# Graph attention and a product-key FFN on one core: VectorE's sums of a visit taken two visits later, after the next exponential's input

### What does this kernel compute?

```python
xl = (x @ Wl).reshape(n, H, D)
xr = (x @ Wr).reshape(n, H, D)
msg = xl[src] + xr[dst]
act = jnp.where(msg > 0, msg, NEG_SLOPE * msg)
e = jnp.einsum('ehd,hd->eh', act, att)
m = jax.ops.segment_max(e, dst, num_segments=n)
p = jnp.exp(e - m[dst])
denom = jax.ops.segment_sum(p, dst, num_segments=n)
alpha = p / (denom[dst] + 1e-16)
out = jax.ops.segment_sum(alpha[..., None] * xl[src], dst, num_segments=n)
```

### What does the change do?

VectorE's `dve_sums` leaves the end of a step, where it took the visit `before`, and stands between the exponents' input and the weights, where it takes the visit `prior`, one further back. The step gets one more argument for it. The exponents now stand ahead of the loads of registers. A turn's list of visits is shifted, so that a turn has objects for visits `4i` to `4i+7`, and a step is taken out of the loop at its start.

```diff
-            def turn(i, n):
-                at = [Visit(u, U * i + u, i) for u in range(U)]
-                at += [Visit(u, U * i + U + u, i + 1) for u in range(n)]
-                at += [None] * (2 if n == 0 else 0)
-                for u in range(U if n else U - 1):
-                    both(at[u + 1], at[u], at[u + 2], at[u + 3])
-                return at[U - 1]
-
-            front(Visit(0, 0, 0), Visit(1, 1, 0), Visit(2, 2, 0))
+            def visit(i, k):
+                return Visit(k % U, U * i + k, i + k // U)
+
+            def turn(i, end=False):
+                v = [visit(i, k) for k in range(U if end else 2 * U)] + [None] * U
+                for k in range(U - 2 if end else U):
+                    both(v[k + 2], v[k + 1], v[k], v[k + 3], v[k + 4])
+                return v
+
+            v = [visit(0, k) for k in range(U)]
+            front(v[0], v[1], v[2])
+            both(v[1], v[0], None, v[2], v[3])
             with eng.Fori(0, later) as i:
-                turn(i, 3)
-            last(turn(later, 0))
+                turn(i)
+            v = turn(later, True)
+            last(v[U - 1], v[U - 2])
...
-            def dve_both(at, before, after, then):
-                for x in (before, at):
-                    if x.w is None:
+            def dve_both(at, before, prior, after, then):
+                dve_exponents(before.v)
+                for x in (prior, at):
+                    if x is not None and x.w is None:
                         x.load_window(dve)
-                dve_exponents(before.v)
                 if then is not None:
                     dve_entry(then)
+                if prior is not None:
+                    dve_sums(prior)
                 dve_weigh(before.u, before.v, 0)
                 dve_weigh(before.u, before.v, 1)
                 if then is not None:
@@ -1030,10 +1036,10 @@
                 dve_maxima(at)
                 if after is not None:
                     dve_mask(after.u)
-                dve_sums(before)
-
-            def dve_last(at):
+
+            def dve_last(at, prior):
                 dve_exponents(at.v)
+                dve_sums(prior)
                 dve_weigh(at.u, at.v, 0)
                 dve_weigh(at.u, at.v, 1)
                 dve_sums(at)
```

More of the change, by code:

```diff
@@ L446, in sp_front @@
                     .then_inc(drow_in, 16)
-            run_visits(sp, lambda at, after, then: sp_front(at), lambda at, before, after, then: sp_front(at), lambda at: None)
+            run_visits(sp, lambda at, after, then: sp_front(at), lambda at, before, prior, after, then: sp_front(at), lambda at, prior: None)
             phase(sp, 2)
@@ L516, in pool_front @@
                                                 bass.IndirectOffsetOnAxis(ap=idx[u][:, t:t + 1], axis=0)).then_inc(g_in[u][b], 16)
-            run_visits(pool, lambda at, after, then: pool_front(at), lambda at, before, after, then: pool_front(at), lambda at: None)
+            run_visits(pool, lambda at, after, then: pool_front(at), lambda at, before, prior, after, then: pool_front(at), lambda at, prior: None)
             phase(pool, 2)
@@ L614, in act_front, with act_both @@
                 act_edge_hots(at)
-            def act_both(at, before, after, then):
+            def act_both(at, before, prior, after, then):
                 act_scores(at.par, at.v)
@@ L624, in act_both, with act_last @@
                 act_edge_hots(at)
-            def act_last(at):
+            def act_last(at, prior):
                 act_factor(at.par, at.v)
@@ L1394, in pe_front, with pe_both @@
                 pe_rows_and_messages(at, after)
-            def pe_both(at, before, after, then):
+            def pe_both(at, before, prior, after, then):
                 pe_scores(at.v)
@@ L1400, in pe_both, with pe_last @@
                 pe_sums(before.par, before.v)
-            def pe_last(at):
+            def pe_last(at, prior):
                 pe_exponents(at)
```

### What did one profiled run look like?

The page is one execution under the profiler, slowest core; times in us unless marked ns, Lnnn a source line. Parts: engine busy times, 40 slices in busy tenths (PEclk is TensorE's granted clock), DMA queues, the critical chain, the costliest instruction groups (busy, mean ns, idle before and its releaser), DMA issues.

```text
span 1724.7 us, 26316 instructions
## 1 busy us (share of the span) xinstructions
PE 1543.2 (89%) x8285; PEld 1026.5 (60%) x8329; DVE 1221.3 (71%) x3387; ACT 588.1 (34%) x1156; POOL 448.0 (26%) x467
## 2 busy tenths in 40 slices
PE   2947898989888898878799999989999999999997
PEld 1633555555555555544678777765666666667673
DVE  6664787778777777766367777678686767677773
ACT  0105777778777777742211211101110000000000
POOL 0008777777777777400000000000000000000000
PEclk9978999999999999989899999999999999999999
DMA  5015433344334443231100001321122121110121
GB/s 194 0 50 148 132 111 111 111 119 124 113 112 115 117 114 111 75 131 64 50 28 14 27 14 62 125 104 56 41 90 90 41 90 46 36 51 32 55 101 46
DMA packets 51846, 140.09 MB, mean 81 GB/s; under 512 B 14492, under 2 KB 18076, under 8 KB 51808
## 3 DMA queue, kind: packets, MB, share of 16 engines
q0 software_dynamic: 21120, 63.66, 13.3%
q1 hardware_dynamic: 30688, 75.95, 12.4%
HBM read 127.22 MB, written 12.35 MB: 81 GB/s over the span
## 4 chain that ended last, share of the span: by engine, by line
PE 50%; DVE 3%; PEld 1%; issue 1%; ACT 1%; DVEq 0%; PEldq 0%; DMA 0%; ACTq 0%; SPq 0%
PE ps L1509 15%; PE ps L1491 14%; PE ps L1454 12%; PE ps L1476 3%; PE ps L1426 2%; PE ps L1463 1%; PE ps L1500 1%; DVE arena L1197 1%; DVE arena L1205 1%; PEld ps L1491 1%; PE ps L1435 1%; PEld ps L1476 0%; ACT arena L643 0%; DVE xs L1063 0%; DVE xs L1223 0%
## 5 line engine op out<-in xcount | busy, mean ns | idle before, releaser
L1509 PE MATMUL ps<-slot,arena 128*128 128x512 f32 x480 | 213.0, 602 | 5.6 <-DVE arena L1217 3.2
L1491 PE MATMUL ps<-arena,slot 128*128 (+1 forms) x960 | 211.4, 381 | 2.9 <-ACT arena L694 2.9
L586 ACT ACTIVATE arena<-ps 128x512 bf16<-128x512 f32 x352 | 189.9, 592 | 46.2 <-PE ps L1351 46.0
L515 POOL DMA_INDIRECT arena<-xl_rows,arena x176 | 188.7, 1072 | 46.7 <-issue 41.5
L515 POOL DMA_INDIRECT slot<-xl_rows,arena x176 | 187.5, 1065 | 46.7 <-issue 40.8
L1491 PEld LDWEIGHTS ps<-arena,slot 128*128 128x128 f32 x960 | 182.5, 191 | 28.3 <-issue 3.7
L1197 DVE SCALAR_TENSOR_TENSOR arena<-arena 128x128 f32<-128x128 f32 x640 | 171.5, 346 | 12.1 <-DMA arena<-comp_rows 8.2
L1375 PE MATMUL ps<-arena 128*128 128x260 f32 x704 | 170.3, 394 | 2.4 <-DVE arena L981 2.4
L1509 PEld LDWEIGHTS ps<-slot,arena 128*128 128x128 f32 x480 | 92.6, 193 | 117.2 <-issue 113.1
L1375 PEld LDWEIGHTS ps<-arena 128*128 128x128 f32 x704 | 132.1, 193 | 32.5 <-issue 9.8
L1307 PE MATMUL ps<-arena 128*128 128x512 bf16 x484 | 123.6, 390 | 27.9 <-DVE arena L942 20.9
(11 more groups left out here) (243 smaller groups left out, 2234.9 us busy)
## 6 DMA issues: line engine op xcount, KB each, us to landing
arena<-comp_rows SPq DMA_DIRECT2D x40, 576.5 KB, 3.6
arena<-in_dst SPq DMA_DIRECT2D x44, 512.0 KB, 4.0
slot<-in_down_t POOLq DMA_DIRECT2D x3, 2048.0 KB, 8.7
slot<-in_up POOLq DMA_DIRECT2D x3, 2048.0 KB, 8.1
comp_rows<-arena SPq DMA_DIRECT2D x10, 576.5 KB, 2.9
xs<-in_x SPq DMA_DIRECT2D x4, 1024.0 KB, 10.6
out<-xs SPq DMA_DIRECT2D x4, 1024.0 KB
arena<-xl_rows,arena POOLq DMA_INDIRECT x176, 2.7
```

Source lines behind the costliest of these rows:

```text
L515: pool.indirect_dma_start(gath[u][:, t, :], None, xl_dram[:, :], bass.IndirectOffsetOnAxis(ap=idx[u][:, t:t + 1], axis=0)).then_inc(g_in[u ...
L586: act.activation(rows, banks(ROW_BANK[k % 3]).rearrange("p (h n) -> p h n", h=2), ACT.Copy)\
L1491: last = pe.matmul(banks(6, 2)[:, j * GT:(j + 1) * GT], dn_s[q][:, k, j * P:(j + 1) * P], hg[:, k, :], start=(k == 0), stop=(k == KD - 1))
L1509: last = pe.matmul(banks(2 + 2 * i + n), v_t[:, b, i * P:(i + 1) * P], up_s[q][:, b, n * 512:(n + 1) * 512], start=(b == 0), stop=(b == EB ...
```

### What were the times without the change?

| | us |
|---|---|
| median of 3 runs | 1730.57 |
| lowest and highest run | 1728.40, 1731.99 |
| the profiled execution's time | 1726.59 |
| its span in the trace | 1724.7 |
| TensorE, VectorE, ScalarE busy in the span | 1543.2, 1221.3, 588.1 |

### Did it help?

The edit cost 1.5% of the run time.

The changed kernel takes 1759.19 us (median of 6 runs, 1756.26 to 1763.45) against 1733.15 us for the kernel before (median of 6, 1728.40 to 1734.64): 1.0149 times the time before, with an interval of 1.0129 to 1.0168. It is 26 us slower, and outside the range that was predicted.

The account below looks back on a forecast made before the run. VectorE was taken to set the visits' pace. Per turn 0.35 + 0.35 + 1.0 - 0.85 = about +0.8 us, over nearly eleven turns some 8 us, 6 kept: 1736.5 us, range 1727.5 to 1743.

Parts of the forecast that it names:

- the wait for the exponential: VectorE's 1.49 us between exponents' start and weights: claimed filled by two register loads of about 0.7 us, not free for sums.
- The plain step: Two of a turn's four steps: mask to weights claimed to take 3.29 us for 2.94 before, +0.35 us each.
- The turn's first step: Step with four loads on VectorE: mask to weights claimed at 4.7 us, equal to the old path.
- The second step: A turn's second step, now with four loads: mask to weights claimed at 4.7 us, 1.0 us more than before.
- The case named against it: Four loads overlap, 0.8 us then 0.5 each; both long steps shrink 0.5 us, time 1727 us; chance of faster 0.2.
- The credit of 0.85 us a turn: In a turn's first step, earlier exponents were claimed to remove VectorE's 0.85 us wait for ScalarE's copies.
- the longer row of loads: Four register loads on VectorE in each of a turn's first two steps, claimed to take 2.9 us.
- a quarter of the sum: Of some 8 us summed over nearly eleven turns, only 6 was kept, as a load's size was an estimate.

### Why was the prediction wrong, point by point?

**The main cause.** VectorE's chain of work sets the length of a visit: exponents, weights, one-hots, mask and maxima, one step after another, and in this chain the sums now stand behind register loads. A step reads 2 to 4 table entries into registers between the exponents and the sums, at 0.7 to 0.8 us each, and VectorE computes nothing meanwhile. The wait into which the sums were moved was made of these loads. Before, the sums (1.11 us) lay partly under TensorE's making of the exponents' input; now they come on top. With the sums alone put back the kernel took 1736.1 us, 1.0018 times the kernel before (0.9999 to 1.0036), against 1759.2 with the change: the place of the sums, with the load that it brings, is 23 of the 26 us. With the sums left in their new place and the loads moved behind the weights, but for one load in two steps of four, it took 1685.8 us: the new place costs time because loads stand in front of it.

**That the wait for the exponential was not free: right.** The profile named ScalarE's exponential for 1.27 us of VectorE's idle time in each step, and the prediction took it for two register loads, so that the sums would come on top. With the loads moved behind the weights in the kernel before, that idle time was 0.33 us and the kernel took 1691.5 us.

**The plain step (two loads, two steps of a turn's four), predicted +0.35 us: right, a little small.** The exponents were to start earlier, since the sums are no longer in front of them: mask to exponents went from 1.45 to 0.67 us (0.72 predicted). Exponents to weights went from 1.46 or 1.49 to 2.70: 1.11 for the sums, and 1.59 for two loads where 1.46 had been taken. Steps went from 13.14 to 13.57 us, +0.43.

**The turn's first step, predicted to stay as it was: right.** It has four loads, before partly ahead of the exponents and now all behind them, and it went from 15.00 to 15.09 us.

**The second step, with one load more, predicted +1.0 us: right, a little small.** Four loads take 3.1 us and mask to weights 4.89 (4.7 was predicted). The step went from 13.92 to 15.17 us, +1.25. The case named against it, that loads in a row overlap and the kernel comes out at 1727 us, did not occur: four loads took twice what two do.

**The credit of 0.85 us a turn: the step that failed.** The prediction let the earlier exponents remove a wait of 0.85 us of VectorE for ScalarE's copies, once a turn. That wait was read from one turn. Over the whole trace, only 3 of the ten turns have it (0.71, 0.85 and 0.79 us before the second masked row copy); in the others the same instruction waits 0.22 us (once 0.27), as everywhere. In that step of those three turns TensorE's granted clock was 0.77, 0.89 and 0.88; in six of the seven others it was 1.00. The three and one of the six (start and end in us, length, busy time of TensorE, its weight loads, VectorE, ScalarE and GpSimd, then TensorE's granted clock), with six matmuls of the next messages in the turn that was read and in the undisturbed one:

```profile
324.49:339.22 14.73, 13.69 (x98) 8.76 (x98) 10.78 (x19) 10.53 (x23) 9.82 (x11) 0.77 0.35 99
380.51:395.39 14.88, 13.54 (x103) 7.72 (x104) 10.78 (x20) 10.50 (x23) 9.97 (x10) 0.89 0.35 98
436.68:450.60 13.92, 12.07 (x103) 7.47 (x104) 10.67 (x19) 10.49 (x23) 9.15 (x9) 1.00 0.37 106
491.88:506.69 14.81, 13.47 (x103) 8.23 (x104) 10.79 (x20) 10.49 (x23) 9.90 (x11) 0.88 0.35 99
...
381.96 2.74 PE L1307 MATMUL ps<-arena 128*128 128x512 bf16 x6
...
437.99 1.47 PE L1307 MATMUL ps<-arena 128*128 128x512 bf16 x6
```

So the wait goes with a stretch of lower clock on TensorE, behind which ScalarE's copies come late, and is not a cost that each turn has. The three steps are 0.81 to 0.96 us longer than the 13.92 of the others, so the credit could be worth 0.27 us a turn at most over the ten turns, not 0.85. A usual turn's steps before sum to 55.2 us, and it is on such a turn that the +2.5 us is read, with no such wait to remove.

**A wait that was not foreseen: about 0.35 us a turn.** In nine of the ten turns one of the two plain steps takes 13.9 us after the change, not 13.57. The rows of two steps of the changed kernel, in the same columns:

```profile
377.38:390.95 13.57, 12.26 (x106) 7.48 (x104) 10.77 (x19) 10.61 (x23) 10.25 (x11) 1.00 0.41 117
390.95:404.84 13.89, 13.71 (x104) 7.64 (x102) 10.88 (x19) 10.45 (x23) 10.44 (x11) 0.88 0.42 120
```

TensorE's matmuls stand idle longer for VectorE's maxima after the change (54.7 us over all visits, 24.6 before), and TensorE was granted 0.88 of its clock on average in the later one, part of it at 1.2 and the rest at 2.4 GHz. It is busy for 13.71 of 13.89 us there. In that step six matmuls of the next messages took 2.74 us, where they take 1.47 in the step before, ScalarE's copies came later, and VectorE waited for them in turn:

```profile
391.17 2.74 PE L1313 MATMUL ps<-arena 128*128 128x512 bf16 x6
...
398.73 1.23 DVE L994 TENSOR_TENSOR arena<-arena 128x2048 bf16<-128x2048 bf16 x1 [0.20 <-ACT arena L590]
```

In the other three steps VectorE's chain is not held up so, and the lower clock costs some 0.35 us of the 2.5 us of a turn. In four of the ten turns the first step took 15.4 to 15.5 us as well, with 0.53 to 0.67 us of wait for TensorE ahead of the exponents in place of 0.25. That the longer steps brought the lower clock, and not the other way round, is argued and not shown: with the sums alone put back the granted clock in the visits was 0.96 (0.98 before, 0.94 with the change) at 1736.1 us, and no run held the clock fixed.

**The sum.** Predicted per turn: 0.35 + 0.35 + 1.0 - 0.85 = about 0.8 us. Measured on a usual turn: 0.43 and 0.74 (with the wait of some 0.3) for the plain steps, 1.25 for the step with one more load, and 0.09 for the first, together 2.5; the mean over the ten turns is 2.3, and the visits as a whole grew by 23 us. The direction and its reason held. The size did not: 8 us was summed and 26 measured, because a credit was taken from a turn that was not typical (0.94 of the 1.7 us that are missing in a turn: -0.85 predicted, +0.09 measured in its place), a wait for ScalarE was not foreseen (some 0.35) and the longer row of loads was taken too short (0.25); and then a quarter of the sum was dropped for caution on the wrong side.

### What carries over to other kernels?

Before work is moved into a wait, ask what the engine's own sequencer does in that wait: the profile puts idle time down to the last semaphore, and register loads, which it does not count as busy, can be what fills it. Here a load from a table into a register cost its full 0.7 to 0.8 us where VectorE had nothing to execute meanwhile, and no visible time where it was issued right behind 2.36 us of weights: the order of a few lines was worth 42 us in the kernel before and 73 in the changed one, while the move of the sums, with most loads out of its way, made a difference of 5.7 us that is not shown to be its own. And a term that enters a sum once for each turn of a loop has to be read in several turns, with TensorE's granted clock beside it.

### What did the runs show that was not expected?

Two runs with the register loads issued behind the weights, one of the kernel before and one of the changed kernel, show most of this.

In these traces VectorE's queue did not run ahead past an instruction that waits. In the changed kernel the exponents wait 0.24 to 0.26 us for TensorE, and the loads behind them start only when that wait is over (404.9, against the exponents' start at 404.84); the same holds in each of the 20 steps from 304 to 578 us. It did run ahead of one that is busy: issued behind the weights, the loads start 0.1 us into them (405.9, against 405.76). The Trainium skill, in "Advanced Engine Details and Errata", section "Sequencer Loop", has engine instructions pushed into a queue, where they wait for semaphores and resources; the loads that run under busy weights agree with that, while the loads behind waiting exponents did not start before that wait was over, and here the trace decides.

Once a turn, where the loop branches, VectorE stands idle for 0.53 us before the exponents in the kernel before with late loads. In the changed kernel the exponents wait 0.25 us for TensorE there as in every step, and nothing of the branch shows, which fits the turn's first step growing by 0.09 us only.

In the kernel before with late loads, the small cast L965 took 0.39 us in most steps and not 0.17. In three such steps it ended within 0.01 us of an indirect DMA instruction of GpSimd (at 403.61, 416.26 and 429.89). Whether that instruction holds it up was not tested.
